# Routed experts in 43 tiles of 128 slots with x stationary, their weights split into halves once and kept in DRAM

### What is the reference?

```python
x = x + attn(cond(x, cond_8, ...), ...)      # cond: per batch, shared MLP + top 2 of 8 MLPs (256 -> 1024 -> 256)
x = x + ffn(cond2(x, cond_8, ...), ...)      # cond2: a base matrix and LoRA

def ffn(x, ...):                              # E = 12, HS = 512, HR = 768
    xf = x.reshape(-1, Dm)
    ys = _geglu(xf @ Ws1 + bs1) @ Ws2 + bs2
    logits = (xf @ Wr + br) / TAU
    top_val, top_idx = jax.lax.top_k(logits, 2)
    top_w = jax.nn.softmax(top_val, axis=-1)
    h = jnp.einsum('nd,edh->enh', xf, We1) + be1[:, None, :]
    act = _geglu(h)                           # a, g = split(h); a * gelu(g)
    yE = jnp.einsum('enh,ehd->end', act, We2) + be2[:, None, :]
    yr = jnp.einsum('end,ne->nd', yE, w)      # w: top_w at the two chosen experts, else 0
    return (ys + yr).reshape(B, T, Dm)
```

### Which lines change?

- A tile of the routed experts has 128 slots, and there are 43 of them. For gate and up the tokens' head or tail stands in TensorE and the weights move, 512 columns (a and gate of a pair) at a time. The hidden values then come out with tokens in the partitions, so they are transposed by TensorE (two transposes of 128x128 for each pair) before they are split.
- The routed experts' weights are split in `stage_cond`, in 108 pieces of 128x512: GpSimd issues the load of a piece, ScalarE makes its head, VectorE its tail in place, and GpSimd issues the stores of both to a new DRAM tensor `w_split`. Three buffers of each go round. Every pair of `stage_cond` has 0 to 2 pieces behind its own work.
- `stage_experts` loads heads and tails of an expert once (3 x 1.5 MB), three experts are held at a time, and the next is loaded when the last tile of the expert three before it is done. GpSimd has no arithmetic left in this stage.
- Biases are added on VectorE as rows; they are loaded once for each expert by a broadcast.

The diff, cut to its core (of the lines that are taken away only those at the top are shown):

```diff
-ES = 256
+ES = 128
+NBUF = 3
 NT = (2 * T + E * (ES - 1)) // ES
 SLOTS = NT * ES
 FFN_PAIRS = HR // PAIR
+B_W = 2 * HR + D
...
+        slots = k.attn_raw[:, 0:S_N]
+        EB = 3
+        PIECES = E * FFN_PAIRS * 3
+        PER = PIECES // STEPS
+        assert PER % EB == 0 and PER == 27
+        HALF = ([2, 1, 1, 1, 1, 1, 1, 1, 1, 1, 1, 2], [2, 2, 1, 1, 1, 2, 1, 1, 1, 1, 0, 0])
+        COUNT = HALF[0] + HALF[1]
+        FIRST = [sum(COUNT[:q]) for q in range(NQ + 1)]
+        assert FIRST[NQ] == PER
+        e_raw = [sb(f"e_raw{i}", [P, PIECE]) for i in range(EB)]
+        e_hi = [sb(f"e_hi{i}", [P, PIECE], F32R)[:, :] for i in range(EB - 1)]
+        e_hi.append(k.rows_sb[:, 0:PIECE].bitcast(F32R))
+        e_in = [sem(f"e_in{i}") for i in range(EB)]
+        e_out = [sem(f"e_out{i}") for i in range(EB)]
+        e_hi_ok = sem("e_hi_ok")
+        e_lo_ok = sem("e_lo_ok")
...
+            def load(p):
+                chunk, i = divmod(p, 3)
+                pool.dma_start(e_raw[p % EB][:, :],
+                               k.ffn_w[chunk // FFN_PAIRS, chunk % FFN_PAIRS][:, i * PIECE:(i + 1) * PIECE]
+                               ).then_inc(e_in[p % EB], 16)
+            def store(p):
+                chunk, i = divmod(p, 3)
+                cols = slice(i * PIECE, (i + 1) * PIECE)
+                pool.wait_ge(e_lo_ok, p + 1)
+                pool.dma_start(k.w_split[chunk][:, 0, cols], e_hi[p % EB].bitcast(F32)).then_inc(e_out[p % EB], 16)
+                pool.dma_start(k.w_split[chunk][:, 1, cols], e_raw[p % EB][:, :]).then_inc(e_out[p % EB], 16)
+            for p in range(EB - 1):
+                load(p)
+            for p in range(PIECES):
+                store(p)
+                if p + EB - 1 < PIECES:
+                    if p >= 1:
+                        pool.wait_ge(e_out[(p - 1) % EB], 32 * ((p - 1) // EB + 1))
+                    load(p + EB - 1)
+                if PER <= p < PER + NT:
+                    pool.dma_start(x_v[p - PER], slots[:, :]).then_inc(x_out, 16)
+                if p == PER + NT:
+                    pool.dma_start(k.out[T:T + ES, :], slots[:, 0:D]).then_inc(x_out, 16)
+            for i in range(EB):
...
                         batch_heads(*done)
+                    for i in range(FIRST[q], FIRST[q + 1]):
+                        act.wait_ge(e_in[i % EB], it * (16 * PER // EB) + 16 * (i // EB + 1))
+                        act.activation(e_hi[i % EB], e_raw[i % EB][:, :], ACT.Copy).then_inc(e_hi_ok, 1)
...
                                           ALU.subtract).then_inc(c_ok, 1)
+                    for i in range(FIRST[q], FIRST[q + 1]):
+                        dve.wait_ge(e_hi_ok, it * PER + i + 1)
+                        dve.tensor_tensor(e_raw[i % EB][:, :].bitcast(F32R), e_raw[i % EB][:, :],
+                                          e_hi[i % EB].bitcast(F32), ALU.subtract).then_inc(e_lo_ok, 1)
...
+        w = [sb(f"w{j}", [P, NBUF, 2, CHUNK], F32R) for j in range(NP)]
+        bias = sb("bias", [P, NBUF, B_W])
...
+            def load(e):
+                s = e % NBUF
+                sp.dma_start(bias[:, s, :], k.ffn_b[e:e + 1, :].broadcast_to([P, B_W])).then_inc(b_in[s], 16)
                 for j in range(NP):
+                    sp.dma_start(w[j][:, s, :, :].bitcast(F32), k.w_split[e * NP + j]).then_inc(w_in[s][j], 16)
+            def landed(e):
+                s, n = e % NBUF, 16 * (e // NBUF + 1)
+                sp.wait_ge(b_in[s], n)
+                for j in range(NP):
+                    sp.wait_ge(w_in[s][j], n)
+                    sp.sem_inc(ready, 1)
+            for e in range(NBUF):
+                load(e)
+            landed(0)
+            for e in range(NBUF, E):
+                landed(e - 2)
+                end = sp.value_load(k.tile_end[0:1, e - NBUF:e - NBUF + 1], min_val=1, max_val=NT)
+                sp.wait_ge(yo_ok, end)
+                load(e)
+            landed(E - 2)
+            landed(E - 1)
...
+            def biased(n):
+                t, j = divmod(n, NP)
                 if j == 0:
+                    slot[t] = dve.value_load(k.tile_b[0:1, t:t + 1], min_val=0, max_val=NBUF - 1)
+                dve.wait_ge(gu_ok, n + 1)
+                if n >= 2:
+                    dve.wait_ge(hid_ok, n - 1)
+                dve.tensor_tensor(ag[n % 2][:, :, :].rearrange("p m d -> p (m d)"),
+                                  ps_ag[j][:, :, :].rearrange("p m d -> p (m d)"),
+                                  bias[:, ds(slot[t], 1), j * 2 * PAIR:(j + 1) * 2 * PAIR].rearrange("p o d -> p (o d)"),
+                                  ALU.add).then_inc(ag_ok, 1)
+            def product(n):
+                dve.wait_ge(gelu_ok, n + 1)
+                if n >= 2:
+                    dve.wait_ge(ht_ok, n - 1)
+                dve.tensor_tensor(hid[n % 2][:, :], ag[n % 2][:, 0, :], g_act[n % 2][:, :], ALU.mult).then_inc(hid_ok, 1)
+            def hidden_tails(n):
+                dve.wait_ge(h_hi_ok, n + 1)
+                dve.tensor_tensor(h_lo[n % 2][:, :, :], hidden(ps_h, n), h_hi[n % 2][:, :, :].bitcast(F32), ALU.subtract
+                                  ).then_inc(h_lo_ok, 1)
...
+            for n in range(N):
+                t, j = divmod(n, NP)
+                if n + 1 < N:
+                    product(n + 1)
+                if j == 0 and 1 <= t and t + 1 < NT:
+                    x_tails(t + 1)
+                if j == 1 and t >= 1:
+                    copy_out(t - 1)
+                if n + 2 < N:
+                    biased(n + 2)
+                if n + 1 < N:
+                    hidden_tails(n + 1)
+            copy_out(NT - 1)
...
+            def act_gate(n):
+                t, j = divmod(n, NP)
                 if j == 0:
+                    e = pe.value_load(k.tile_e[0:1, t:t + 1], min_val=0, max_val=E - 1)
+                    slot[t] = (e, pe.value_load(k.tile_b[0:1, t:t + 1], min_val=0, max_val=NBUF - 1))
+                    pe.wait_ge(x_lo_ok, t + 1)
+                e, s = slot[t]
+                pe.wait_ge(ready, e * NP + j + 1)
+                if n >= NP:
+                    pe.wait_ge(ag_ok, n - NP + 1)
+                wh, wl = (w[j][:, ds(s, 1), h, 0:2 * PIECE].rearrange("p o (m c d) -> p c (o m) d", m=2, c=C) for h in range(2))
+                o = ps_ag[j][:, :, :]
+                for c in range(C):
+                    xh, xl = x_hi[t % 2][:, c, :], x_lo[t % 2][:, c, :]
+                    pe.matmul(o, xh, wh[:, c], start=(c == 0), stop=False)
+                    pe.matmul(o, xh, wl[:, c], start=False, stop=False)
+                    mm = pe.matmul(o, xl, wh[:, c], start=False, stop=(c == C - 1))
+                mm.then_inc(gu_ok, 1)
...
+            def turn_hidden(n):
+                pe.wait_ge(hid_ok, n + 1)
+                if n >= 2:
+                    pe.wait_ge(h_lo_ok, n - 1)
                 for i in range(2):
+                    mm = pe.transpose(hidden(ps_h, n)[:, i, :], hid[n % 2][:, i * P:(i + 1) * P], ident)
+                mm.then_inc(ht_ok, 1)
+            def down(n):
+                t, j = divmod(n, NP)
+                if j == 0 and t >= 2:
+                    pe.wait_ge(yo_ok, t - 1)
+                pe.wait_ge(h_lo_ok, n + 1)
+                o, s = ps_o[t % 2][:, 0:D], slot[t][1]
+                for i in range(2):
                     cols = slice(2 * PIECE + i * D, 2 * PIECE + (i + 1) * D)
+                    wh, wl = (w[j][:, ds(s, 1), h, cols].rearrange("p o d -> p (o d)") for h in range(2))
+                    hh, hl = h_hi[n % 2][:, i, :], h_lo[n % 2][:, i, :]
+                    pe.matmul(o, hh, wh, start=(j == 0 and i == 0), stop=False)
+                    pe.matmul(o, hh, wl, start=False, stop=False)
+                    mm = pe.matmul(o, hl, wh, start=False, stop=(j == NP - 1 and i == 1))
                 mm.then_inc(down_ok, 1)
...
+            turn(0)
+            turn(1)
+            act_gate(0)
+            act_gate(1)
+            turn_hidden(0)
+            for n in range(N):
+                t, j = divmod(n, NP)
+                if n + 2 < N:
+                    act_gate(n + 2)
+                if n + 1 < N:
+                    turn_hidden(n + 1)
+                down(n)
+                if j == 2 and t + 2 < NT:
+                    turn(t + 2)
...
+    k.w_split = dram("w_split", (E * FFN_PAIRS, P, 2, CHUNK))
```

More of the change, by code:

```diff
@@ L67 @@
 C_IOTA = C_SEG + TT * E
-C_J256 = C_IOTA + E
-C_TILE = C_J256 + E * 8
-C_TOK = C_TILE + NT * E
+C_STEP = C_IOTA + E
+C_J = C_STEP + E
+C_TILE = C_J + T // ES
+C_TOK = C_TILE + NT
 C_W = C_TOK + TT
@@ L254, in _ @@
                 batch(STEPS - 1, half)
+            sp.wait_ge(e_out[EB - 1], 32 * (PIECES // EB))
+            sp.dma_start(k.rows_sb[:, :], k.rows).then_inc(par_in, 16)
             sp.wait_ge(par_in, 48)
@@ L1413, in stage_experts @@
[L1413 to L1416, removed]
+        N = NT * NP
+        XR = 6
+        YR = 3
+        ident = k.head_sb[:, C_ID:C_ID + P]
```

(147 more changed lines are left out.)

206 lines of the change are left out of this document (45 added, 161 removed).

### What does the profiler show before the change?

The page is one execution under the profiler, slowest core; times in us unless marked ns, Lnnn a source line. Parts: engine busy times, 40 slices in busy tenths (PEclk is TensorE's granted clock), DMA queues, the critical chain, the costliest instruction groups (busy, mean ns, idle before and its releaser), DMA issues. The chain is left out here.

```text
span 1048.9 us, 26005 instructions
## 1 busy us (share of the span) xinstructions
PE 975.1 (93%) x9414; PEld 940.2 (90%) x9414; DVE 697.3 (66%) x1233; ACT 613.5 (58%) x1219; POOL 323.3 (31%) x303
## 2 busy tenths in 40 slices
PE   6999999999999999889769799489999999999995
PEld 5999999999999999767648688489999999999995
DVE  6757475747575757555655634278888888888883
ACT  5646364646464646444224333188888888888882
POOL 0061000000000000054323272045655555566664
PEclk9999999999999999999869899889999999999998
DMA  7579151515171513201110132287777777777742
GB/s 269 206 215 331 32 191 63 192 60 191 61 261 65 181 65 116 72 18 39 23 23 1 61 141 101 77 336 218 240 237 232 238 231 235 233 234 231 230 131 31
DMA packets 57067, 160.20 MB, mean 153 GB/s; under 512 B 14401, under 2 KB 32578, under 8 KB 56866
## 3 DMA queue, kind: packets, MB, share of 16 engines
q1 hardware_dynamic: 44082, 136.89, 36.7%
q0 software_dynamic: 12912, 22.25, 9.8%
HBM read 136.22 MB, written 20.80 MB: 150 GB/s over the span
## 5 line engine op out<-in xcount | busy, mean ns | idle before, releaser
L1523 POOL TENSOR_TENSOR e_w_lo<-e_w_raw,e_w_hi 128x512 fp32r<-128x512 f32 x81 | 120.1, 1483 | 135.6 <-DVE e_w_lo L1619 121.1
L1563 ACT ACTIVATE e_w_hi<-e_w_raw 128x512 fp32r<-128x512 f32 x243 | 143.2, 623 | 4.0 <-DMA e_w_raw<-in_ffn_w 4.0
L623 POOL TENSOR_TENSOR b_v_pad<-attn_raw,rows_sb 128x128 f32<-128x128 f32 x32 | 13.7, 458 | 375.1 <-ACT attn_raw L683 375.0
L368 DVE TENSOR_TENSOR a_w_lo<-a_w_raw,a_w_hi 128x512 fp32r<-128x512 f32 x204 | 128.2, 683 | 1.2 <-ACT a_w_hi L287 1.2
L381 DVE SCALAR_TENSOR_TENSOR a_hid<-a_ps_u,a_w_col,a_g_act 128x512 f32<-128x512 f32 x96 | 72.0, 750 | 82.0 <-ACT a_g_act L303 82.0
L441 PE MATMUL a_ps_g<-a_x_hi,a_w_hi 128*128 128x256 f32 x384 | 110.0, 287 | 12.7 <-DVE a_x_lo L373 9.3
L303 ACT ACTIVATE a_g_act<-a_ps_g 128x512 f32<-128x512 f32 x96 | 57.3, 597 | 109.4 <-PE a_ps_u L443 109.4
L287 ACT ACTIVATE a_w_hi<-a_w_raw 128x512 fp32r<-128x512 f32 x204 | 112.7, 616 | 3.1 <-DMA a_w_raw<-in_cond_w 3.1
L384 DVE TENSOR_TENSOR a_h_lo<-a_hid,a_h_hi 128x512 fp32r<-128x512 f32 x96 | 66.4, 692 | 70.5 <-ACT a_h_hi L308 70.5
L460 PE MATMUL a_ps_d<-a_h_hi,a_w_hi 128*128 128x256 f32 x384 | 108.9, 284 | 2.1 <-DVE a_h_lo L384 2.1
L443 PE MATMUL a_ps_g<-a_x_hi,a_w_lo 128*128 128x256 f32 x384 | 109.5, 285 | 0.0
(11 more groups left out here) (217 smaller groups left out, 3164.1 us busy)
## 6 DMA issues: line engine op xcount, KB each, us to landing
e_w_raw<-in_ffn_w SPq DMA_DIRECT2D x81, 768.0 KB, 6.9
a_w_raw<-in_cond_w SPq DMA_DIRECT2D x68, 768.0 KB, 4.3
x_slots<-a_slots POOLq DMA_DIRECT2D x27, 258.0 KB, 5.5
e_x_raw<-x_slots SPq DMA_DIRECT2D x27, 258.0 KB, 2.8
e_b<-in_be POOLq DMA_DIRECT2D x27, 128.0 KB, 3.7
a_x_raw<-in_xT SPq DMA_DIRECT2D x8, 256.0 KB, 5.0
b_x_raw<-in_xT SPq DMA_DIRECT2D x8, 256.0 KB, 4.4
d_x_raw<-x SPq DMA_DIRECT2D x8, 256.0 KB, 2.6
```

The source lines that it names most:

```text
L368: dve.tensor_tensor(w_lo[:, slot, cols], w_raw[raw][:, cols], w_hi[:, slot, cols].bitcast(F32), ALU.subtract).then_inc(w_lo_ok, 1)
L1523: pool.tensor_tensor(w_lo[:, slot, cols], w_raw[slot][:, cols], w_hi[:, slot, cols].bitcast(F32), ALU.subtract).then_inc(wd_lo_ok, 1)
L1563: act.activation(w_hi[:, slot, cols], w_raw[slot][:, cols], ACT.Copy).then_inc(w_hi_ok, 1)
```

### What were the times without the change?

| | |
|---|---|
| time, median of 3 | 1047.82 us (1047.24 to 1047.84) |
| the profiled execution | 1050.54 us, of which the span is 1048.9 us |
| TensorE busy | 975.1 us (93%) |
| VectorE busy | 697.3 us (66%) |
| ScalarE busy | 613.5 us (58%) |
| GpSimd busy | 323.3 us (31%) |
| granted TensorE clock, mean | 0.967 of full |
| moved by DMA | 160.20 MB, mean 153 GB/s |

### Faster or slower?

The kernel now needs 14.1% more time.

The changed kernel takes 1195.64 us (median; 1191.12 to 1198.75), the kernel before 1047.58 us beside it: a ratio of 1.1413, 95% interval 1.1393 to 1.1432. The profiled execution has a span of 1196.8 us, 147.9 us more than before.

A forecast was written before the change was run, and what follows sets the result against it. TensorE was taken to bound both changed stages. From 1048 us, a net 29 us gained among the experts and 40 us lost in stage_cond gave 1059 us, range 1012 to 1115 us.

The forecast's parts named there:

- a loss of 40 us in the first stage: In stage_cond, splitting the weights in pieces costs 40 us: 24 us of VectorE stalls and 16 us for DMA.
- a gain of 29 us among the experts: In the expert stage, 43 new tiles save 35 us against 27 old ones, less 6 us for the first expert's weights.
- The direction: Whole kernel: slower, chance 0.57, against faster at 0.38 and within 0.2% at 0.05.
- the transfers of the pieces: In stage_cond, 85 MB beside the stage's 54 MB want 330 GB/s; DMA's part of the cost is 16 us.
- The 325 GB/s: DMA rate at full share, taken from 276 GB/s using 0.85 of the DMA engines in the kernel before.
- VectorE's lag: In stage_cond, VectorE falls 0.54 us behind in eight pairs a batch; about 3 us of stall in 8 batches, 24 us.
- the tile: In the expert stage, a new tile of 18 512-column matmuls, 18 of 256 and 8 transposes takes 7.35 us, at most 7.6.
- The 6 us for the first expert's weights: At the expert stage's start, the first expert's 4.7 MB must land before it runs at speed, put at 6 us.
- The 512-column matmuls: In the new expert tile on TensorE, each of 18 such matmuls takes at most 0.23 us.

### Why the prediction missed

The forecast was 1059 us (1012 to 1115), with a loss of 40 us in the first stage and a gain of 29 us among the experts. Measured: 1195.64 us. The direction was right, though given only a chance of 0.57; the size was not, nor was the sign of the experts' part: the first stage cost 113 us, and the experts gave nothing back but took 24 us more.

**The main cause: the transfers of the pieces were priced as bandwidth.** The prediction put them at 16 us, by 330 GB/s wanted against an estimated 325 GB/s to be had, and mentioned in passing that three buffers look only two pieces ahead. This is the step that failed: it left out that engines wait in line for a piece. ScalarE and VectorE take their instructions in order, so a head that waits for its load also holds the heads of the stage's own weights and of the hidden values behind it, and TensorE stands for the hidden tail: 75.4 us in 33 stands, where it had been 2.1 us. ScalarE itself stood 104 us for loads of pieces; at one such stand, of 2.27 us, the next head of hidden values came 6.8 us after the last, where a pair had taken 4.37 us. With the transfers left out and the engine work kept, the first stage ended at 448.7 us; with the transfers kept and nobody waiting for them it ended at 447.4 us; with both, at 548.4 us. So about 100 us of the 113 come only when the engines wait for the transfers, and neither the work nor the bytes alone bring them. The 325 GB/s was no ceiling either: with nobody waiting DMA moved 321 GB/s at a share of 0.92, and in the first 27 us of the changed kernel's expert stage, with other transfers, 393 GB/s at 0.98. A smaller loss stays even then: the last store landed at 470.4 us, 35 us after the first stage of the kernel before had ended.

**How a buffer's round holds the line.** A buffer is free only when the stores of its head and tail have landed, and only then is the next load issued. By the medians of the changed kernel's trace, from issue to landing:

```profile
a_e_raw<-in_ffn_w POOLq DMA_DIRECT2D x108, 256.0 KB, 5.4
w_split<-a_e_raw POOLq DMA_DIRECT2D x108, 256.0 KB, 4.3
```

That is 9.7 us of landing in a round of three pieces. Three issues of 0.54 us, a head of 0.63 us and a tail of 0.69 us make it an estimated 12.6 us, while the pairs want three pieces in about 11.7 us (27 pieces in 24 pairs of 4.37 us). Over 36 rounds these 0.9 us would be some 32 us, near the 35 us by which the ring ended late with nobody waiting. The rest of the 100 us comes on top of that sum, when engines and ring wait for each other's turn; GpSimd stood 267.3 us for conversions and 49.0 us for the landing of stores:

```profile
POOL w_split L299 <- DVE a_e_raw L457: 267.3, 100, 13.1
POOL a_e_raw L291 <- DMA w_split<-a_e_raw: 49.0, 36, 5.7
```

Without the stores the stage ended at 471.0 us: the round with one landing in it nearly keeps up. The Trainium skill, "DMA: Bandwidth & Descriptors", section "Anatomy of one DMA — SWDGE (gpsimd) path", fits 2.0 us plus the bytes over 436e3 us for a transfer issued by GpSimd, an estimate of 2.6 us for 262,144 bytes. The trace has 4.3 and 5.4 us with DMA at 0.79, so here the measured rows decide; with the stores left out and DMA at 0.61 the loads took 3.4 us, nearer to it.

**A quarter of the loss appears as clock.** It was not in the prediction. TensorE was idle 77 us more and busy 36 us more for the same 3389 matmuls, at a mean granted clock of 0.93 in place of 1.00; with nobody waiting for the pieces it was busy 8 us more at a clock of 1.00, so some 28 us go with the clock. That a full clock would have ended the stage earlier by as much is not shown, since TensorE might have stood longer for the pieces instead. By the Trainium skill, "TensorE: Matmul & The Clock Gate", part 1, the throttled clock is the default state and activity releases it; the traces agree, in that more idle time went with the lower clock.

**VectorE's lag was overpriced.** The prediction had 24 us for a lag of 0.54 us in each of eight pairs. Engine work alone, with the transfers left out, cost 13.5 us, and TensorE stood 8.3 us for hidden tails, up to 3.7 us at a time. The sign and the mechanism stand, the term was nearly twice too large.

**The experts: the tile was nearly right, one term was missing.** 7.35 us were predicted for a tile, 7.6 us at the most; 8.7 us were measured. TensorE reads the tile's expert and buffer into registers at each tile, and the prediction gave that no time. The chain that ended last, changed kernel, at the start of a tile (start, duration, what):

```profile
1000.63 0.12 PE e_ps_o L1699
1000.75 0.12 PE e_ps_o L1700
1000.87 1.32 issue
1002.19 0.52 PE e_ps_ag L1675
1002.71 0.24 PE e_ps_ag L1676
```

With the two values as constants in TensorE's program a tile took 7.6 us and the expert stage 354.8 us, 20.8 us less than before the change, where 29 had been predicted; with the loads made twice it took 470.6 us. The diff showed these loads. In the kernel before only ScalarE, VectorE, GpSimd and SyncE made such loads in this stage, and a stand of theirs was hidden by TensorE's work, for TensorE was busy through all of 200 us there. The Trainium skill, "DMA: Bandwidth & Descriptors", section "Latency and other measured facts", has a floor of about 600 ns for a `tensor_load`. If these register loads are such, two of them come to an estimate of 1.2 us; the stand measured 1.1 us by the waits and 1.3 us in the chain above, which agrees.

**The smaller terms.** The 6 us for the first expert's weights were 1.7 us: the first gate matmul came 13.7 us after the stage's start (797.3 to 811.0) and had come 12.0 us after it. The 512-column matmuls were bounded well; two of them follow each other in the timeline of TensorE:

```profile
1003.03 0.39 PE L1675 MATMUL e_ps_ag<-e_w,e_x_hi 128*128 x1
1003.26 0.39 PE L1676 MATMUL e_ps_ag<-e_w,e_x_hi 128*128 x1
```

0.23 us apart, the bound that was used. Not foreseen were 6.4 us between the end of the first stage's work and attention: a row of biases takes the place of the third buffer, and its load, issued at 546.3 us when the last stores had landed, held the barrier for 9.5 us. Nor were 4.4 us in the stages between, whose cause is open; the granted clock there was 0.89 in place of 0.91.

**What stays open.** Why a round costs as much as it does was separated only in part: the run without stores took their bytes away with their landing, and shortened the loads too. How the rest of the 100 us splits between the landings and the order of GpSimd's instructions, which issues no load before the piece two ahead of it is converted, is not shown either. The order matters: with the load issued before the stores, but behind the wait for the landing of the last piece's stores, the first stage ended at 682.1 us. A deeper ring might have told more; a fourth set of buffers of this size does not fit, since 1376 bytes a partition are left in that stage, and it was not tried. What the expert stage without the register loads still missed of the forecast gain (20.8 us of 29) is mostly the tile: 7.6 for 7.35 us, 43 times, is 11 us, and the start gave some 4 us back.

### What carries over to other kernels?

Work slipped into the idle time of an engine that takes its instructions in order is cheap only if its operands are surely there: price the round of its buffer (load landing, conversion, store landing, issue) over the number of buffers, against the time that the loop around it takes for a piece, before looking at shares of busy time or of bandwidth. Here bandwidth said 16 us and the ring cost 100. The sum is a floor: it gives some 32 us, and the waiting of in-order engines for each other added the rest.

Where an engine is the bottleneck, a register load in its stream can be time (here 1.1 us for two): look which engine makes it. And before moving a wait ahead of an issue, ask what else stands behind that wait.

### What did the runs show that was not expected?

- GpSimd's issue of a 256 KB transfer took 0.54 us, where it was 0.72 us for 258 KB transfers in the kernel before and the prediction took some 0.8 us; the three issues of a piece were not what held the ring.
- DMA moved 321 GB/s on average for 427 us at a share of 0.92 with only 10 us of standing on TensorE, while 272 GB/s went with 84 us of standing. A high DMA share was not the sign of the trouble; the idle times in front of the piece's instructions were.
- A longer stand can cost more than its own time: stands of 1.1 us a tile left the granted clock at 1.00, stands of 2.4 us a tile went with 0.92, and a tile took 2.1 us more where the stand had grown by 1.3 us.
